# Grouped-query attention: the softmax shift moved into ScalarE's exponential, the gate as a full sigmoid, and gating and normalising in one operation per head

## The chip, the core and the metric

The kernel runs on one core of a Trainium2 chip. The metric is the device time of one execution in microseconds. Its engines are TensorE (PE in the profile; its weight loads are PEld), VectorE (DVE), ScalarE (ACT), GpSimd (POOL) and SyncE (SP), each with a queue of its own; order between them is kept by semaphores. SBUF is the working memory, PSUM the memory that TensorE writes.

## What is computed

Two decoder layers over 16 sequences of 128 tokens with 512 channels: a quantised state-space block, cross attention, a mixture of experts, grouped-query attention with a gate, latent cross attention and a feed-forward block. The change touches the grouped-query attention alone:

```python
qkv = x @ w_qkv.T
qg, k, v = jnp.split(qkv, [2 * H * D, 2 * H * D + KV * D], axis=-1)   # H, KV, D = 16, 4, 128
q, gate = jnp.split(qg, 2, axis=-1)
...
q = _rope(_layernorm(q, q_norm_w, q_norm_b), cos, sin)
k = _rope(_layernorm(k, k_norm_w, k_norm_b), cos, sin)
scores = jnp.einsum('bhqd,bhkd->bhqk', q, k) / math.sqrt(D)
scores = jnp.where(causal[None, None], scores, -jnp.inf)
attn = jax.nn.softmax(scores, axis=-1)
out = jnp.einsum('bhqk,bhkd->bhqd', attn, v)
out = out.transpose(0, 2, 1, 3).reshape(B, S, H * D)
out = out * jax.nn.sigmoid(gate)
return out @ w_o.T
```

## The kernel before

The stages run one after the other, with a barrier between them. `stage_gqa` takes 64 units: 4 sets of heads (one key/value head with its 4 query heads, `HS = 4`) times 16 sequences of 128 tokens. Unit i belongs to set i // 16 and sequence i % 16. Every matmul of a projection is made three times with bf16 halves of both operands (`split_matmul`, lines 1062 to 1064).

The work of a unit is spread over five steps. `staggered` calls, on each engine, a fixed list of parts in a fixed order; a part listed as (lag, f) works in step n on unit n - lag. On TensorE a step is: q projection (0), output projection `wo` (4), transposes of the exponentials `pT_t` (2), key and value projection `kv` (0), gate projection (1), transposes of q and k (`qT_t`, `kT_t`, L2014 and L2008, 1), transposes of the gated output `oT_t` (3), probabilities times values `pv` (2), scores with the mask added (L2022, L2023, 1). On ScalarE: exp (2), copy of q (0), tanh (2), copy of the transposed exponentials (2), copies of k and v (0), of transposed q (L1891) and k (1), and the high half of the transposed output (3). On VectorE: rotate (1), residual (4), total (2), stats (0), o_low (3), recip (2), shift (1), normalise (2).

On VectorE, `stats` makes mean and variance of five heads (the last small operation of the variance is L1963) and centres the rows (L1964). `rotate` multiplies by cosines (L1969, two tensors in SBUF), adds GpSimd's sines (L1972, the same) and scales each of five heads (L1978). `shift` takes the row maximum out of PSUM (L1931) and subtracts it (L1934). `total` sums the exponentials (L1938), `recip` doubles the sum (L1942) and inverts it (L1944). `normalise` multiplies (tanh + 1) by the product in PSUM (L1916) and then by 1 over the doubled sum (L1918, two tensors in SBUF). `o_low` (L1922) makes the low half of the transposed output.

On GpSimd, each step has the root of the variance (L1858, waits for L1963) and two sine products (L1853). In the last 8 of the 16 steps of sets 0 to 2 a piece of the next set's weights follows: a copy to bf16 (L1755) and the rest to bf16 (L1757), which waits for the copy. TensorE's q projection waits, at the first unit of a set, for all 8 pieces (`wl_ready`).

The scores lie in one PSUM bank (`b_s`), which also receives the transposed k of the next unit. So `kT_t` waits until the scores have been read. The exponentials lie in SBUF, two units deep; the gate, 1/sum and v are four units deep.

Of the kernel before, what the change touches and what calls it, by code (L numbers as in the profile page):

```python
# [10 lines left out]
ALU = mybir.AluOpType  # L11
# [1708 lines left out]
def stage_gqa(c, d):  # L1720
# [12 lines left out]
    def sem(s):  # L1733
        return c.sem("g1_" + s)

    b_q, b_kv, b_g, b_qT, b_s, b_pT, b_o, b_out = (bank(c, b) for b in range(8))
    with ExitStack() as keep:
# [23 lines left out]
        with ExitStack() as early:  # L1761
# [10 lines left out]
            def prepare(g):  # L1772
# [19 lines left out]
                for j in range(PIECES):  # L1792
# [12 lines left out]
        kT = c.sb("g1_kT", [P, P], ctx=tmp)  # L1805
        qT = c.sb("g1_qT", [P, 512], ctx=tmp)
        ex = c.sb("g1_exp", [P, 2, 512], ctx=tmp)
        mx = c.sb("g1_max", [P, 2, HS], ctx=tmp)
        sm = c.sb("g1_sum", [P, 2, HS], ctx=tmp)
        rsum = c.sb("g1_rsum", [P, 4, HS], ctx=tmp)  # L1810
        pT = c.sb("g1_pT", [P, 512], ctx=tmp)
# [4 lines left out]
            sem(x + "_psum") for x in ("q", "kv", "gate", "kT", "qT", "scores", "pT", "pv", "oT", "wo"))  # L1816
        rq, rk, v_ready, th_ready, kT_ready, qT_ready, exp_ready, pT_ready, oh_ready = (
            sem(x + "_ready") for x in ("q_raw", "k_raw", "v", "tanh", "kT", "qT", "exp", "pT", "oh"))
        vs, var_ready, xc_ready, rc_ready, rot_sum, rot_ready, mx_ready, sub_ready, sum_ready, rs_ready, go, o_ready, ol_ready, x_done = (
            sem(x) for x in ("var_steps", "var_ready", "centred", "cos_ready", "rot_sum", "rot_ready", "max_ready", "shifted_ready",  # L1820
                             "sum_ready", "rsum_ready", "o_gated", "o_ready", "ol_ready", "x_done"))
        rs_sin, rstd_ready, sum2 = sem("sin_ready"), sem("rstd_ready"), sem("sum_doubled")

        def setw(w, i):
            return at(w, (i // NT) % 2)
# [4 lines left out]
        with nc.Block() as block:  # L1830
# [33 lines left out]
            @block.scalar  # L1864
            def _(act):
                def q_copy(i, s):
                    act.wait_ge(q_ps, i + 1)
                    wait(act, rc_ready, i - 1)
                    wait(act, rs_sin, (i - 1) * 2)
                    act.activation(raw[:, s, 0:512], b_q, ACT.Copy).then_inc(rq, 1)  # L1870

                def kv_copy(i, s):
                    act.wait_ge(kv_ps, i + 1)
                    wait(act, pv_ps, i - 3)
                    act.activation(raw[:, s, 512:], b_kv[:, 0:DH1], ACT.Copy).then_inc(rk, 1)
                    act.activation(at(v, i % 4), b_kv[:, DH1:2 * DH1], ACT.Copy).then_inc(v_ready, 1)

                def tanh(i, s):
                    act.wait_ge(g_ps, i + 1)
                    wait(act, go, i - 3)  # L1880
                    act.activation(at(th, i % 4), b_g, ACT.Tanh, scale=0.5).then_inc(th_ready, 1)

                def kT_copy(i, s):
                    act.wait_ge(kT_ps, i + 1)
                    wait(act, s_ps, i)
                    act.activation(kT[:], b_s[:, 0:P], ACT.Copy).then_inc(kT_ready, 1)

                def qT_copy(i, s):
                    act.wait_ge(qT_ps, i + 1)
                    wait(act, s_ps, i)  # L1890
                    act.activation(qT[:], b_qT, ACT.Copy).then_inc(qT_ready, 1)  # L1891

                def exp(i, s):
                    act.wait_ge(sub_ready, i + 1)
                    act.activation(ex[:, s, :], ex[:, s, :], ACT.Exp, scale=scale).then_inc(exp_ready, 1)

                def pT_copy(i, s):
                    act.wait_ge(pT_ps, i + 1)
                    wait(act, pv_ps, i)
                    act.activation(pT[:], b_pT, ACT.Copy).then_inc(pT_ready, 1)  # L1900

                def o_high(i, s):
                    act.wait_ge(oT_ps, i + 1)
                    wait(act, wo_ps, i)
                    act.activation(oh[:], b_out, ACT.Copy).then_inc(oh_ready, 1)

                staggered(act, U, [(2, exp), (0, q_copy), (2, tanh), (2, pT_copy), (0, kv_copy), (1, qT_copy), (1, kT_copy),
                                   (3, o_high)], peel=4)

            @block.vector  # L1910
            def _(dve):
                def normalise(i, s):
                    dve.wait_ge(pv_ps, i + 1)
                    dve.wait_ge(th_ready, i + 1)
                    wait(dve, oT_ps, i)
                    dve.scalar_tensor_tensor(o[:], at(th, i % 4), 1.0, b_o, ALU.add, ALU.mult).then_inc(go, 1)  # L1916
                    dve.wait_ge(go, i + 1)
                    dve.tensor_tensor(heads(o[:]), heads(o[:]), spread(at(rsum, i % 4), DH1), ALU.mult).then_inc(o_ready, 1)  # L1918

                def o_low(i, s):  # L1920
                    dve.wait_ge(oh_ready, i + 1)
# [7 lines left out]
                def shift(i, s):  # L1929
                    dve.wait_ge(s_ps, i + 1)  # L1930
                    dve.tensor_reduce(mx[:, s, :], heads(b_s), AX.X, ALU.max).then_inc(mx_ready, 1)  # L1931
                    dve.wait_ge(mx_ready, i + 1)
                    wait(dve, pT_ps, i - 1)
                    dve.tensor_tensor(heads(ex[:, s, :]), heads(b_s), spread(mx[:, s, :], P), ALU.subtract).then_inc(sub_ready, 1)  # L1934

                def total(i, s):
                    dve.wait_ge(exp_ready, i + 1)
                    dve.tensor_reduce(sm[:, s, :], heads(ex[:, s, :]), AX.X, ALU.add).then_inc(sum_ready, 1)  # L1938

                def recip(i, s):  # L1940
                    dve.wait_ge(sum_ready, i + 1)
                    dve.tensor_scalar(sm[:, s, :], sm[:, s, :], 2.0, None, ALU.mult).then_inc(sum2, 1)  # L1942
                    dve.wait_ge(sum2, i + 1)
                    dve.reciprocal(at(rsum, i % 4), sm[:, s, :]).then_inc(rs_ready, 1)  # L1944

                def stats(i, s):
# [38 lines left out]
            def _(pe):  # L1985
# [18 lines left out]

                def kT_t(i, s):
                    pe.wait_ge(rot_ready, (i + 1) * H5)
                    wait(pe, sub_ready, i)
                    pe.transpose(b_s[:, 0:P], rot[:, s, 512:], c.ident_f[:]).then_inc(kT_ps, 1)  # L2008

                def qT_t(i, s):  # L2010
# [12 lines left out]
                    pe.matmul(b_s, c.ident_b[:], flat(mask[:]), start=False, stop=True, skip_group_check=True).then_inc(s_ps, 1)  # L2023

                def pT_t(i, s):
                    pe.wait_ge(exp_ready, i + 1)
                    wait(pe, pT_ready, i)
                    for h in range(HS):
                        hh = slice(h * P, (h + 1) * P)
                        ins = pe.transpose(b_pT[:, hh], ex[:, s, hh], c.ident_f[:])  # L2030
                    ins.then_inc(pT_ps, 1)

                def pv(i, s):
                    pe.wait_ge(pT_ready, i + 1)
                    pe.wait_ge(v_ready, i + 1)
                    wait(pe, go, i)
                    for h in range(HS):
                        hh = slice(h * P, (h + 1) * P)
                        ins = pe.matmul(b_o[:, hh], pT[:, hh], at(v, i % 4), start=True, stop=True)
                    ins.then_inc(pv_ps, 1)  # L2040

                def oT_t(i, s):
                    pe.wait_ge(o_ready, i + 1)
                    wait(pe, x_done, i)
                    for h in range(HS):
                        hh = slice(h * P, (h + 1) * P)
                        ins = pe.transpose(b_out[:, hh], o[:, hh], c.ident_f[:])
                    ins.then_inc(oT_ps, 1)
# [630 lines left out]
```

## Time and profile before

| | |
|---|---|
| median of 3 runs | 3871.68 us (3870.98 to 3871.88) |
| the profiled execution | 3870.51 us, its span 3868.8 us |
| mean granted TensorE clock | 0.921 |
| busy over the span | PE 3244.1 us (84%), DVE 2858.2 (74%), ACT 1533.1 (40%), POOL 1769.6 (46%) |
| the stage, 1671 to 2531 us (860 us) | PE 815.56 us, DVE 730.45, ACT 256.53, POOL 317.23; clock 0.98 |

The profile is one execution. Its page gives the busy time of each engine, the span in 40 slices, the DMA queues, the chain of work that ended last and the costliest groups of instructions. Further views of the same trace are a table of busy time by windows, the waits (which engine and line waited for which), a timeline in order of time, and single lines with their durations. Each row of a timeline gives the start in us from the span's beginning, the time until the last of the merged instructions ended, engine, line and operation with output and inputs, the count, and in brackets the idle time before it with what ended it. Recorded times of instructions of one engine overlap a little, since they are pipelined: the next starts before the last has ended. For POOL they are rough.

### The profile page before, as it was taken

What the parts mean: (1) busy time and instruction counts of PE and PEld (TensorE: products, weight loads), DVE (VectorE), ACT (ScalarE), POOL (GpSimd) and SP (SyncE); (2) the same over time, 40 slices, a digit from 0 to 9 for tenths busy, and PEclk for the clock granted to TensorE, in tenths of its full rate; (3) what the DMA queues carried; (4) which work ended last, traced back from release to release, by engine and by line L of the source; (5) the groups of instructions that cost most, each with busy time, mean ns of one, the idle gap of its engine ahead of it and who ended that gap; (6) DMA issues with size and microseconds to landing.
All of it is one profiled execution on the core that took longest, in us unless ns stands there. A gap on an engine that the chain in (4) does not pass through costs nothing. (4 is left out here: it accounts for less than half of the span.)

```text
span 3868.8 us, 61974 instructions
## 1 busy us (share of the span) xinstructions
PE 3244.1 (84%) x17538; PEld 2011.6 (52%) x17538; DVE 2858.2 (74%) x4632; ACT 1533.1 (40%) x2546; POOL 1769.6 (46%) x1168
## 2 busy tenths in 40 slices
PE   3389973899898446789898989959999999978999
PEld 1168841688575423356565656625555555544444
DVE  5789967899776563579888888866777777775555
ACT  3577735677343121133232323334444444432111
POOL 1289932899311045244344342206665666641221
PEclk9689986899899568889999999979999999998999
DMA  3100011000201163210101000020000000000001
GB/s 123 44 1 0 0 44 44 1 0 0 60 19 39 75 211 80 91 39 1 38 0 38 0 0 0 0 87 17 17 8 16 16 16 16 8 19 25 24 24 43
DMA packets 56662, 124.52 MB, mean 32 GB/s; under 512 B 9580, under 2 KB 19292, under 8 KB 53888
## 3 DMA queue, kind: packets, MB, share of 16 engines
q1 hardware_dynamic: 50368, 113.64, 8.3%
q0 software_dynamic: 3920, 8.44, 1.1%
q10 hardware_dynamic: 2288, 1.34, 0.1%
q8 instruction: 48, 0.79, 0.1%
q14 instruction: 38, 0.31, 0.0%
HBM read 102.76 MB, written 20.64 MB: 32 GB/s over the span
## 5 line engine op out<-in xcount | busy, mean ns | idle before, releaser
L709 DVE TENSOR_TENSOR_SCAN X<-wq_in,pair 128x1024 f32<-128x1024 f32 x256 | 562.4, 2264 | 49.5 <-ACT wq_in L674 24.5
L751 POOL TENSOR_TENSOR X<-X,cbc 128x1024 f32<-128x1024 f32 x256 | 539.8, 2137 | 22.8 <-DVE X L709 19.9
L803 PE MATMUL pair<-X,ident_f 128*128 128x256 f32 x2048 | 486.8, 381 | 14.4 <-POOL X L751 14.4
L803 PEld LDWEIGHTS pair<-X,ident_f 128*128 128x128 f32 x2048 | 371.5, 191 | 64.6 <-POOL X L751 19.9
L674 ACT ACTIVATE wq_in<-dt,A 128x508 f32 (+1 forms) x512 | 325.3, 707 | 131.7 <-DVE X L709 131.5
L2331 POOL TENSOR_TENSOR l_yl<-l_A,l_yh 128x512 bf16<-128x512 f32 x192 | 222.1, 1157 | 275.4 <-ACT l_yh L2298 275.4
L1858 POOL TENSOR_TENSOR g_rstd<-g_var,minus_half 128x5 f32<-128x5 f32 x64 | 102.2, 1597 | 518.6 <-DVE g_var L1963 518.6
L1062 PE MATMUL pair<-g_wh,g_zh 128*128 (+2 forms) x768 | 267.3, 348 | 24.8 <-POOL g_wl L1757 23.0
L2360 DVE SCALAR_TENSOR_TENSOR X<-pair,l_rsum,X 128x512 f32 (+1 forms) x256 | 190.4, 746 | 106.4 <-PE pair L1064 106.4
L1063 PE MATMUL pair<-g_wl,g_zh 128*128 (+2 forms) x768 | 267.1, 348 | 0.0
L1064 PE MATMUL pair<-g_wh,g_zl 128*128 (+2 forms) x768 | 267.1, 348 | 0.0
L2325 POOL TENSOR_TENSOR l_A<-l_A,l_B 128x512 f32<-128x512 f32 x192 | 241.1, 1270 | 53.2 <-DVE l_B L2351 53.1
L792 PE MATMUL pair<-b_diag,dtuT 128*128 128x256 bf16 x1024 | 156.9, 277 | 13.8 <-DVE X L709 11.4
L1156 PE MATMUL pair<-ident_f,n_z 128*128 128x128 f32 x256 | 63.4, 402 | 101.3 <-DVE n_z L1123 101.2
L1062 PE MATMUL pair<-ff_zh,ff_wh 128*128 (+1 forms) x352 | 134.5, 382 | 1.8 <-PEq L1079 1.8
L2351 DVE TENSOR_TENSOR l_A<-pair,l_tab 128x512 f32<-128x512 f32 x192 | 131.5, 685 | 5.6 <-POOL l_yl L2331 1.6
L1063 PE MATMUL pair<-ff_zl,ff_wh 128*128 (+1 forms) x352 | 134.5, 382 | 0.0
L1064 PE MATMUL pair<-ff_zh,ff_wl 128*128 (+1 forms) x352 | 134.4, 382 | 0.0
L2494 POOL TENSOR_TENSOR ff_wh<-ff_wf,zero 128x1536 bf16<-128x1536 f32 x11 | 30.2, 2748 | 227.4 <-PE pair L1064 227.3
L2351 DVE TENSOR_TENSOR l_B<-pair,l_tab 128x512 f32<-128x512 f32 x192 | 130.9, 682 | 3.3 <-PE pair L1064 3.3
L792 PEld LDWEIGHTS pair<-b_diag,dtuT 128*128 128x128 bf16 x1024 | 99.6, 99 | 57.8 <-DVE X L709 15.5
L1853 POOL TENSOR_TENSOR g_rs<-g_raw,g_wsin 128x320 f32<-128x320 f32 x128 | 126.3, 1005 | 0.0
(415 smaller groups left out, 8343.3 us busy)
## 6 DMA issues: line engine op xcount, KB each, us to landing
l_wf<-in_w_latent SPq DMA_DIRECT2D x16, 768.0 KB, 4.2
g_wf<-in_w_qkv SPq DMA_DIRECT2D x4, 2560.0 KB, 8.9
ff_wf<-in_ff_w SPq DMA_DIRECT2D x11, 768.0 KB, 4.3
cbc<-c_rows SPq DMA_DIRECT2D x8, 1024.0 KB, 7.4
ex_wf<-in_ex_w SPq DMA_DIRECT2D x8, 1024.0 KB, 5.9
ex_kept<-kept_counts SPq DMA_DIRECT2D x7, 1024.0 KB, 8.0
expert_sums<-moe_zeros SPq DMA_DIRECT2D x1, 4864.0 KB, 14.7
w_in_f<-in_w_in SPq DMA_DIRECT2D x1, 4096.0 KB, 13.4
```

The costliest lines, as they stand in the source:

```text
L674: ins = act.activation(out[:, :, n, 1:], src[:, :, 1:], ACT.Exp, scale=col(at(c.A, i), nq * SN + n))
L709: dve.tensor_tensor_scan(hst[:, k % RING, :], a, PR[k % 2][:], 0.0, ALU.mult, ALU.add).then_inc(h_ready, 1)
L751: g.tensor_tensor(hst[:, k % RING, :], hst[:, k % RING, :], cbc[:, nq, b0 * SN * P:(b0 + 2) * SN * P], ALU.mult).then_inc(hc_ready, 1)
L792: ins = pe.matmul(out[:, :, hh * HP:(hh + 1) * HP], dtuT[:, s, (b0 + b) * 2 + hh, :], bdiag[:, b0 + b, hh, nq * SN:(nq + 1) * SN, :], star ...
L803: ins = pe.matmul(out, c.ident_f[:], src[:, :, n, :], start=False, stop=(nq == NST // SN - 1 and p == 1 and n == SN - 1))
L1062: pe.matmul(out, lh, rh, start=start, stop=False)
L1063: pe.matmul(out, lh, rl, start=False, stop=False)
L1064: return pe.matmul(out, ll, rh, start=False, stop=stop)
L2325: g.tensor_tensor(A[:, n, :], A[:, n, :], B[:, n, :], ALU.add).then_inc(y_ready, 1)
L2331: g.tensor_tensor(yl[:, s * NQC + n, :], A[:, n, :], yh[:, s * NQC + n, :], ALU.subtract).then_inc(yl_ready, 1)
L2351: ins = dve.tensor_tensor(rows(buf[:, chunk, :]), src, repeated(tab[:, which, chunk, :], 4), ALU.mult)
L2360: dve.scalar_tensor_tensor(xt, b_out[j % 2], at(rsum, i % 4)[:, j:j + 1], xt, ALU.mult, ALU.add).then_inc(x_done, 1)
```

## The change

On ScalarE, the exponential reads the scores from PSUM and takes minus the scaled maximum as its bias, which is one number per row and head; so it is made in four operations of 128 columns. The subtraction on VectorE goes, and a negation of the 128x4 maxima comes in its place. The gate becomes 0.5 tanh(x/2) + 0.5 by a second ScalarE operation, so the sum need not be doubled. Gating and normalising become one operation per head, (product x 1/sum) x gate. The waits follow: `exp_ready` and `go` count four to a unit, `kT_t` waits for the exponentials, which now read the bank, and the negation waits until the exponentials of two units before have read theirs.

```diff
-        mx = c.sb("g1_max", [P, 2, HS], ctx=tmp)
+        mx, nmx = (c.sb("g1_" + n, [P, 2, HS], ctx=tmp) for n in ("max", "neg_max"))
...
                 def tanh(i, s):
                     act.wait_ge(g_ps, i + 1)
-                    wait(act, go, i - 3)
-                    act.activation(at(th, i % 4), b_g, ACT.Tanh, scale=0.5).then_inc(th_ready, 1)
+                    wait(act, go, (i - 3) * HS)
+                    act.activation(at(th, i % 4), b_g, ACT.Tanh, scale=0.5).then_inc(tanh_ready, 1)
+                    act.wait_ge(w_in, 32)
+                    act.wait_ge(tanh_ready, i + 1)
+                    act.activation(at(th, i % 4), at(th, i % 4), ACT.Copy, scale=0.5, bias=0.5).then_inc(th_ready, 1)
...
                 def exp(i, s):
-                    act.wait_ge(sub_ready, i + 1)
-                    act.activation(ex[:, s, :], ex[:, s, :], ACT.Exp, scale=scale).then_inc(exp_ready, 1)
+                    act.wait_ge(nmx_ready, i + 1)
+                    wait(act, pT_ps, i - 1)
+                    for h in range(HS):
+                        hh = slice(h * P, (h + 1) * P)
+                        act.activation(ex[:, s, hh], b_s[:, hh], ACT.Exp, bias=nmx[:, s, h:h + 1], scale=scale).then_inc(exp_ready, 1)
...
                     wait(dve, oT_ps, i)
-                    dve.scalar_tensor_tensor(o[:], at(th, i % 4), 1.0, b_o, ALU.add, ALU.mult).then_inc(go, 1)
-                    dve.wait_ge(go, i + 1)
-                    dve.tensor_tensor(heads(o[:]), heads(o[:]), spread(at(rsum, i % 4), DH1), ALU.mult).then_inc(o_ready, 1)
+                    dve.wait_ge(rs_ready, i + 1)
+                    for h in range(HS):
+                        hh = slice(h * DH1, (h + 1) * DH1)
+                        dve.scalar_tensor_tensor(o[:, hh], b_o[:, hh], at(rsum, i % 4)[:, h:h + 1], at(th, i % 4)[:, hh],
+                                                 ALU.mult, ALU.mult).then_inc(go, 1)
...
                     dve.wait_ge(mx_ready, i + 1)
-                    wait(dve, pT_ps, i - 1)
-                    dve.tensor_tensor(heads(ex[:, s, :]), heads(b_s), spread(mx[:, s, :], P), ALU.subtract).then_inc(sub_ready, 1)
+                    wait(dve, exp_ready, (i - 1) * HS)
+                    dve.tensor_scalar(nmx[:, s, :], mx[:, s, :], -scale, None, ALU.mult).then_inc(nmx_ready, 1)
...
                 def recip(i, s):
                     dve.wait_ge(sum_ready, i + 1)
-                    dve.tensor_scalar(sm[:, s, :], sm[:, s, :], 2.0, None, ALU.mult).then_inc(sum2, 1)
-                    dve.wait_ge(sum2, i + 1)
                     dve.reciprocal(at(rsum, i % 4), sm[:, s, :]).then_inc(rs_ready, 1)
...
                 def kT_t(i, s):
                     pe.wait_ge(rot_ready, (i + 1) * H5)
-                    wait(pe, sub_ready, i)
+                    wait(pe, exp_ready, i * HS)
```

The other waits on `exp_ready`, `go` and `o_ready` (in `total`, `pT_t`, `pv`, `oT_t`) are recounted in the same way.

## Rows read from the trace of the kernel before

**Rows 1.** Table by windows: window, length, busy (count) per engine, TensorE clock, DMA.
```profile
2390.00:2480.00 90.00, 90.00 (x571) 58.95 (x570) 74.08 (x206) 29.36 (x66) 27.18 (x23) 1.00 0.00 0
```

**Rows 2.** Waits of the stage, 1671 to 2531: total us, times, longest.
```profile
PE pair L1062 <- POOL g_wl L1757: 23.0, 3, 7.7
```

**Rows 3.** Timeline of two steps without weight splitting: start, us, engine, line.
```profile
2101.02 0.69 DVE L1931 TENSOR_REDUCE g_max<-pair 128x4 f32<-128x512 f32 x1
...
2110.06 0.17 DVE L1963 SCALAR_TENSOR_TENSOR g_var<-g_var 128x5 f32<-128x5 f32 x1
...
2110.34 0.60 PE L2014 MATMUL pair<-ident_f,g_rot 128*128 128x128 f32 x4
...
2113.32 0.38 PE L1062 MATMUL pair<-g_wh,g_zh 128*128 x1
...
2113.52 0.69 DVE L1931 TENSOR_REDUCE g_max<-pair 128x4 f32<-128x512 f32 x1
```

**Rows 4.** Timeline of one step in which GpSimd splits a piece of weights.
```profile
2037.34 0.17 DVE L1963 SCALAR_TENSOR_TENSOR g_var<-g_var 128x5 f32<-128x5 f32 x1
...
2038.75 0.16 DVE L1942 TENSOR_SCALAR g_sum<-g_sum 128x4 f32<-128x4 f32 x1
...
2039.20 0.66 DVE L1931 TENSOR_REDUCE g_max<-pair 128x4 f32<-128x512 f32 x1
2039.24 1.96 POOL L1853 TENSOR_TENSOR g_rs<-g_raw,g_wsin 128x320 f32<-128x320 f32 x2
...
2041.17 1.67 POOL L1755 TENSOR_TENSOR g_wh<-g_wf,zero 128x896 f32 x1
2041.22 2.17 DVE L1918 TENSOR_TENSOR g_o<-g_o,g_rsum 128x512 f32<-128x512 f32 x1
...
2043.02 2.12 POOL L1757 TENSOR_TENSOR g_wl<-g_wf,g_wh  x1 [0.17 <-POOL g_wh L1755]
...
2043.32 2.50 DVE L1969 TENSOR_TENSOR g_rc<-g_raw,g_wcos 128x640 f32<-128x640 f32 x1
...
2045.94 0.83 DVE L1972 TENSOR_TENSOR g_rc<-g_rc,g_rs 128x640 f32<-128x640 f32 x1
...
2046.81 1.40 DVE L1978 SCALAR_TENSOR_TENSOR g_rot<-g_rc,g_rstd,g_rbias 128x128 f32<-128x128 f32 x5
...
2051.12 0.17 DVE L1963 SCALAR_TENSOR_TENSOR g_var<-g_var 128x5 f32<-128x5 f32 x1
```

**Rows 5.** Timeline about the change from weight set 0 to 1.
```profile
1791.36 0.60 ACT L1891 ACTIVATE g_qT<-pair 128x512 f32<-128x512 f32 x1 [2.50 <-PE pair L2014]
...
1868.10 2.11 POOL L1757 TENSOR_TENSOR g_wl<-g_wf,g_wh  x1 [0.17 <-POOL g_wh L1755]
...
1870.56 0.61 PE L1062 MATMUL pair<-g_wh,g_zh 128*128 x1 [7.67 <-POOL g_wl L1757]
...
1874.97 0.38 PE L1064 MATMUL pair<-g_wh,g_zl 128*128 x1
...
1882.75 0.60 ACT L1891 ACTIVATE g_qT<-pair 128x512 f32<-128x512 f32 x1 [2.50 <-PE pair L2014]
```

**Rows 6.** Timeline of the stage's second step, both engines.
```profile
1687.41 2.55 POOL L1853 TENSOR_TENSOR g_rs<-g_raw,g_wsin 128x320 f32<-128x320 f32 x2
...
1688.17 0.92 DVE L1969 TENSOR_TENSOR g_rc<-g_raw,g_wcos 128x640 f32<-128x640 f32 x1
```

**Rows 7.** Timeline of another step: GpSimd's sines and a small VectorE operation.
```profile
2099.55 1.96 POOL L1853 TENSOR_TENSOR g_rs<-g_raw,g_wsin 128x320 f32<-128x320 f32 x2
...
2100.37 0.22 DVE L1942 TENSOR_SCALAR g_sum<-g_sum 128x4 f32<-128x4 f32 x1
```

**Rows 8.** Single lines of the program: ns min/median/max, first and last start.
```profile
L2360 DVE SCALAR_TENSOR_TENSOR X<-pair,l_rsum,X x256: 736/745/753, 2647.1 to 3463.7; 128x512 f32 x108, 128x512 f32<-128x512 f32 x20
...
L656 ACT ACTIVATE skip_diag<-ident_f,d_high x16: 386/392/398, 199.0 to 946.8; 128x128 bf16<-128x128 f32 x16
...
L1757 POOL TENSOR_TENSOR g_wl<-g_wf,g_wh x8: 1942/1946/1949, 1637.2 to 1664.1; 128x896 bf16<-128x896 f32 x8
```

More of the change, by code:

```diff
@@ L1818, in stage_gqa @@
             sem(x + "_ready") for x in ("q_raw", "k_raw", "v", "tanh", "kT", "qT", "exp", "pT", "oh"))
[L1819 to L1822, printed above, removed]
+        vs, var_ready, xc_ready, rc_ready, rot_sum, rot_ready, mx_ready, sum_ready, rs_ready, go, ol_ready, x_done = (
+            sem(x) for x in ("var_steps", "var_ready", "centred", "cos_ready", "rot_sum", "rot_ready", "max_ready",
+                             "sum_ready", "rsum_ready", "o_gated", "ol_ready", "x_done"))
+        rs_sin, rstd_ready, tanh_ready, nmx_ready = sem("sin_ready"), sem("rstd_ready"), sem("tanh_half_ready"), sem("neg_max_ready")
         def setw(w, i):
@@ L1932, in shift @@
                     dve.wait_ge(mx_ready, i + 1)
-                    wait(dve, pT_ps, i - 1)
-                    dve.tensor_tensor(heads(ex[:, s, :]), heads(b_s), spread(mx[:, s, :], P), ALU.subtract).then_inc(sub_ready, 1)
+                    wait(dve, exp_ready, (i - 1) * HS)
+                    dve.tensor_scalar(nmx[:, s, :], mx[:, s, :], -scale, None, ALU.mult).then_inc(nmx_ready, 1)
                 def total(i, s):
-                    dve.wait_ge(exp_ready, i + 1)
+                    dve.wait_ge(exp_ready, (i + 1) * HS)
                     dve.tensor_reduce(sm[:, s, :], heads(ex[:, s, :]), AX.X, ALU.add).then_inc(sum_ready, 1)
@@ L2025, in pT_t @@
                 def pT_t(i, s):
-                    pe.wait_ge(exp_ready, i + 1)
+                    pe.wait_ge(exp_ready, (i + 1) * HS)
                     wait(pe, pT_ready, i)
@@ L2035, in pv @@
                     pe.wait_ge(v_ready, i + 1)
-                    wait(pe, go, i)
+                    wait(pe, go, i * HS)
                     for h in range(HS):
@@ L2042, in oT_t @@
                 def oT_t(i, s):
-                    pe.wait_ge(o_ready, i + 1)
+                    pe.wait_ge(go, (i + 1) * HS)
                     wait(pe, x_done, i)
```

## The prediction, made before the changed kernel ran

> **What bounds the kernel now.** The change lies in one stage, grouped-query attention, 860 us of the 3868.8. I read it in this order. The table by windows comes first: between 2390 and 2480 us TensorE is busy 90.00 of 90 us at full granted clock, VectorE 74, ScalarE 29 [rows 1]. The timeline of such a step gives its length, from one maximum (L1931) to the next 12.50 us [rows 3]. There TensorE is the bound and what VectorE saves is worth nothing. Then the timeline of a step in which GpSimd also splits a piece of the next weights: from L1963 to L1963 it takes 13.78 us, with VectorE working without a gap [rows 4]. 24 of the 64 steps are such (8 pieces for each of 3 weight sets). Last the change of set. TensorE waits for GpSimd's last piece, 23.0 us in three waits [rows 2], and after such a wait its matmuls start 0.43 us apart in place of 0.215, the lower of its two clock levels (1.2 and 2.4 GHz): 11 starts take 4.41 us, not 2.37, so 2.04 us more [rows 5]. From one q-transpose copy to that six steps on, 91.39 us go by where 75.0 would [rows 5]: 16.4 us too many, 49 over three sets. That is all that this change can reach.
>
> Now the why of the 13.78. I count from the start of L1963 (the variance, which releases GpSimd) as zero. GpSimd runs the root, the two sines from +1.90, L1755 from +3.83 to +5.50, L1757 from +5.68 to +7.80 [rows 4]. VectorE's L1918 starts 0.05 after L1755, takes 2.17, and ends 0.55 after it; L1969 takes 2.50 and ends 0.68 after L1757 [rows 4]. Both read two tensors in SBUF. They wait until GpSimd's instruction is over. L1972 follows 0.12 later, L1978 0.87 after that, and from L1978 to the next L1963 it is 4.31 [rows 4]. So the step is a loop, and GpSimd is in it: 7.80 + 0.68 + 0.12 + 0.87 + 4.31 = 13.78.
>
> **Part by part.** *Steps without splitting (40).* Removed on VectorE: the subtraction (0.6), the doubling with its wait (L1942 to L1931 is 0.45, one slot of 0.10 remains: 0.35), the two gating operations (1.3). Added: a negation of 128x4, some 0.15, and four head operations of 128 elements, which I price by L1978 (five take 1.40, 0.28 apiece [rows 4]): 1.1. VectorE is 1.0 us shorter, ScalarE longer by a Copy of 0.6 and by the exponential in four, with a bias by pointer: L656, 128 wide with a scale by pointer, takes 0.39 [rows 8], so at most 4 x 0.39 = 1.6 for 0.63. ScalarE goes from 33% to about 45%. The p-transposes that wait for the exponential come after 24 matmuls of 0.215 us (q, wo), 5.2 us after q starts at 2113.32 [rows 3]; the exponential is now done at 2113.52 + 0.7 + 0.2 + 1.6 = 2116.0, 2.5 us before. TensorE hides all this, and the cost and the gain are both 0. If that cover were gone, the ScalarE side would cost 1.6 us a step.
>
> *Steps with splitting.* L1918 is gone, so L1969 can take its place behind L1755. L1972 would then be what is caught behind L1757, and its 0.87 leaves the loop. But L1757 itself is held back by the VectorE operation that slips in: in the stage's second step the sines take 2.55 where 1.96 is usual, with an L1969 issued in the first of the pair [rows 4, 6]: 0.59 later. Alone L1757 takes 1.95 [rows 8].
> The new negation is a tensor_scalar from SBUF to SBUF. The doubling, of the same shape, took 0.22 in place of 0.16 when issued at 2100.37 into the first sine, which ends about 2100.53, and ended with it [rows 7]. I take it that it waits for GpSimd. The maximum starts at the latest of two times: when VectorE is free (1.41 + 0.10 = +1.5) and when the scores are there (+3.46 in a step that isn't late [rows 3], earlier by the lateness).
> First piece, lateness 0: maximum +3.4, negation +4.1, caught by L1755 until 5.50; four heads until 6.6; L1969 then meets L1757, which now ends at 5.68 + 1.95 = 7.63. Next L1963 at 7.63 + 5.98 = 13.61, so 1.11 late.
> Later pieces: the negation comes at +3.0 or before, waits for a sine only, and is done by 3.9 at the latest (by 2.95 when 1.8 or more late). L1755 moves to 3.90 to 5.57. The heads end at 4.0 to 5.0, L1969 is caught by L1755 and ends at 6.25, L1757 starts at 5.57 + 0.59 = 6.16 and ends at 8.11, L1972 ends 0.68 later. The next L1963 comes at 8.11 + 0.68 + 0.12 + 4.31 = 13.22: 0.72 late. Lateness reaches TensorE only through the q-transposes, due 12.78 after L1963 (2110.34 less the zero of the step before) [rows 3], and through the set change.
> Set change: TensorE resumes 0.35 after L1757 [rows 5], so at 8.46, where 3.26 is undelayed [rows 3]: 5.20. Per set: 1.11 + 6 x 0.72 + 5.20 + 2.04 = 12.7. The same sum for the kernel now is 7 x 1.28 + (8.15 - 3.26) + 2.04 = 15.9, against 16.4 measured. I take 16.4 - 12.7 = 3.7 a set: 11.2 us in all.
>
> *A rule against the change.* One 512-wide gating operation becomes four of 128. L1978's five start 0.26 us apart and each shows 0.35 (1.40 less four starts), so here the fixed part overlaps [rows 4]. The Trainium skill (VectorE: DVE Perf Modes, The TRN2 errata) says that operations with SBUF sources pay a fixed latency each, and advises tiles of 512 or more. Unoverlapped, by the row, the heads would cost 1.4 and not 1.1; L1969 would still fall into L1755, and the sum stays 11.2.
>
> **The rivals.**
> *Free negation or early heads.* If the negation is not held, or the heads are done by 3.8, L1969 gets in between the sines and L1755: L1755 ends at 6.16, L1972 follows it, L1757 ends at 6.16 + 0.59 + 1.95 = 8.70, and L1978 is the one caught, as if started at 8.56. Loop 12.87. Per set 1.11 + 0.72 + 5 x 0.37 + 5.79 + 2.04 = 11.5: gain 4.9 a set, 14.7 in all, 3857.0. For it: the margin is 0.1 us (heads done at 4.0, L1755 at 3.90).
> *Negation always caught by L1755.* If GpSimd wins between the second sine and L1755, each step is like the first: 7 x 1.11 + 4.72 + 2.04 = 14.5, gain 5.7 in all, 3866.0. Against it: in the second step VectorE got in between two sines back to back [rows 6].
> *The lock no longer matters* (all split steps fall to 12.50): 4.89 + 2.04 a set, gain 28, 3843. Against it: GpSimd's chain stays in the loop.
> *Slower: the head operations are caught too.* Each reads the gate from SBUF, with 1/sum as a pointer scalar in SBUF, and the product from PSUM. If that counts as two SBUF reads, GpSimd regains its turn after each: heads one and two end after L1755 and L1757, three, four and L1969 follow unhindered at 7.7, L1969 ends near 9.1, L1972 at 10.0: loop 10.1 + 4.31 = 14.4, 1.9 late a step. Per set 7 x 1.9 + 4.9 + 2.04 = 20.2, 3.8 more than now: 3883. It decides as soon as a head operation shows more than about 1 us. Against it: L2360 has just this form (PSUM, pointer and tensor in SBUF), runs beside a busy GpSimd in another stage, and never takes more than 0.753 in 256 [rows 8].
> The Trainium skill (SBUF — State Buffer, Who interferes with whom) says that a VectorE instruction with two SBUF inputs contends with a GpSimd one that reads SBUF, that tensor_scalar may use the shared pair as well, and that whichever is issued first blocks the other. The trace agrees for L1918 and L1969 (2.17 and 2.50 us). It leaves the heads free and favours the held negation.
>
> **How the numbers follow.** The profiled execution took 3870.51 (span 3868.8), the median of the runs is 3871.68; a difference goes on either alike. The forecast is 3871.7 - 11.2 = 3860.5. Chances: this case 0.50, free negation or early heads 0.22, always caught 0.14, lock no longer matters 0.04, slower or another mishap 0.10. Range: from 3852, somewhat under the second case, to 3868, somewhat over the third. A measurement of this kernel can tell about 0.2% (7.7 us) from no change, so the line is 3864: faster is the first, second and fourth case less 0.06 for mis-sized terms, 0.70; the same is 0.22, slower 0.08.
>
> **What would show it.** In the profile after: steps without splitting still 12.50 long. In split steps, L1969 of about 2 us or less ending with L1755, L1972 (now 0.83) near 2 us and ending 0.7 after L1757; from L1963 to L1963 13.2. The negation over 0.16 us where a sine or L1755 runs. Head operations of some 0.35, never 1 us. GpSimd's last L1757 ending 8.1 after its L1963, three waits of TensorE of about 8 us each, and 12.7 us too many from step 10 to 16 of a set. Wrong would be: a table load within the loop on ScalarE, TensorE waits in the other 40 steps, or L1978 as the operation that is caught.

## The result, and the profile after

The changed kernel took 3851.39 us (median of 5 runs, 3848.64 to 3851.73), the kernel before, measured beside it on the same chip, 3871.68 us. The ratio is 0.9946, with a 95% interval of 0.9931 to 0.996. So 20.3 us were gained where 11.2 were forecast, and 3851.39 lies 0.6 us under the range. The profiled execution took 3848.64 us (span 3846.9), against 3870.51 (3868.8).

First, where the 21.9 us of difference between the two spans lie. The table cuts both by starts of single lines of the program (its own line numbers before).

| from, to | before | after |
|---|---|---|
| start, first copy of q (L1870) | 1674.1 | 1672.4 |
| to the last residual of the stage (L1927) | 856.4 | 843.1 |
| to the last of the latent keys' low halves (L2135) | 20.3 | 20.2 |
| to the first maximum of the latent stage (L2369) | 73.4 | 71.7 |
| to its first update of X (L2360) | 22.9 | 21.3 |
| to its last | 816.6 | 816.9 |
| to the first product of the feed-forward stage (L2559) | 59.2 | 55.8 |
| to its last addition (L2571) | 338.2 | 338.1 |

The stage itself gives 13.3 us. Stages behind it, whose code is unchanged, give 6.6. The 1.7 ahead of it are chance: the code ahead of the stage is the same in all kernels of this case, and one line of it (L1628) starts between 1569.4 and 1575.5 us in their traces.

The waits of TensorE in the stage, 1660 to 2520 us, in the kernel after: total us, times, longest. It is the row of [rows 2] again.

```profile
PE pair L1062 <- POOL g_wl L1757: 24.0, 3, 8.0
PE pair L2020 <- DVE g_rot L1984: 2.7, 4, 2.0
...
PE pair L2036 <- ACT g_exp L1901: 0.5, 2, 0.3
```

In the kernel before, the row of the transposes of q was this one:

```profile
PE pair L2014 <- DVE g_rot L1978: 16.8, 17, 2.0
```

The three waits for GpSimd are no shorter, and none new of any size has come. What has gone is what TensorE lost in the steps ahead of each of them, where it waited for the scaled q and k at the end of VectorE's work of a step: 16.8 us in 17 waits before, 2.7 in 4 now. One wait of 2.0 us at the start of the stage is in both. The timeline of the kernel after shows it: first the set change of [rows 5], then split steps of the next set, one of them (from 2003.07) with what [rows 4] showed.

```profile
1790.66 0.60 ACT L1894 ACTIVATE g_qT<-pair 128x512 f32<-128x512 f32 x1 [2.58 <-PE pair L2020]
...
1856.39 0.17 DVE L1969 SCALAR_TENSOR_TENSOR g_var<-g_var 128x5 f32<-128x5 f32 x1
...
1862.06 2.25 POOL L1757 TENSOR_TENSOR g_wl<-g_wf,g_wh  x1 [0.17 <-POOL g_wh L1755]
...
1864.66 0.60 PE L1062 MATMUL pair<-g_wh,g_zh 128*128 x1 [8.02 <-POOL g_wl L1757]
...
1869.75 0.45 PE L1062 MATMUL pair<-g_wh,g_oh 128*128 x1
1870.03 0.38 PE L1063 MATMUL pair<-g_wl,g_oh 128*128 x1
...
1877.38 0.60 ACT L1894 ACTIVATE g_qT<-pair 128x512 f32<-128x512 f32 x1 [2.58 <-PE pair L2020]
...
1976.48 0.17 DVE L1969 SCALAR_TENSOR_TENSOR g_var<-g_var 128x5 f32<-128x5 f32 x1
...
1990.01 0.17 DVE L1969 SCALAR_TENSOR_TENSOR g_var<-g_var 128x5 f32<-128x5 f32 x1
...
2003.07 0.17 DVE L1969 SCALAR_TENSOR_TENSOR g_var<-g_var 128x5 f32<-128x5 f32 x1
...
2004.98 1.97 POOL L1853 TENSOR_TENSOR g_rs<-g_raw,g_wsin 128x320 f32<-128x320 f32 x2
2005.77 0.24 DVE L1942 TENSOR_SCALAR g_neg_max<-g_max 128x4 f32<-128x4 f32 x1
...
2006.11 1.13 DVE L1925 SCALAR_TENSOR_TENSOR g_o<-pair,g_rsum,g_tanh 128x128 f32<-128x128 f32 x4
2006.90 1.68 POOL L1755 TENSOR_TENSOR g_wh<-g_wf,zero 128x896 f32 x1
2007.15 2.12 DVE L1975 TENSOR_TENSOR g_rc<-g_raw,g_wcos 128x640 f32<-128x640 f32 x1
...
2008.76 2.26 POOL L1757 TENSOR_TENSOR g_wl<-g_wf,g_wh  x1 [0.17 <-POOL g_wh L1755]
...
2009.39 2.31 DVE L1978 TENSOR_TENSOR g_rc<-g_rc,g_rs 128x640 f32<-128x640 f32 x1
...
2011.73 1.40 DVE L1984 SCALAR_TENSOR_TENSOR g_rot<-g_rc,g_rstd,g_rbias 128x128 f32<-128x128 f32 x5
...
2016.04 0.17 DVE L1969 SCALAR_TENSOR_TENSOR g_var<-g_var 128x5 f32<-128x5 f32 x1
...
2029.11 0.17 DVE L1969 SCALAR_TENSOR_TENSOR g_var<-g_var 128x5 f32<-128x5 f32 x1
```

From q copy to q copy over six steps it is 86.72 us, 11.7 more than 75.0, where it was 16.4 [rows 5]; over three sets 35.0 against 49.2 (16.4, 15.7 and 17.1). That is 14.2 us, and less 1.0 lost in two of the first steps it is 13.2 of the 13.3. The split step is what [rows 4] became: the scaling of the output has gone, the cosine product (L1975) has taken its place behind L1755, the product with the sines added (L1978) is the operation caught behind L1757, ending 0.68 after it. From variance to variance it takes 13.53 us for the first piece of a set (1976.48 to 1990.01), then 13.06 or 13.07 and 12.97 by turns.

Single lines of the kernel after: engine, operation, count, ns min/median/max, first and last start.

```profile
L1925 DVE SCALAR_TENSOR_TENSOR g_o<-pair,g_rsum,g_tanh x256: 331/342/353, 1696.8 to 2506.3; 128x128 f32<-128x128 f32 x128
...
L1942 DVE TENSOR_SCALAR g_neg_max<-g_max x64: 169/170/1245, 1685.9 to 2500.6; 128x4 f32<-128x4 f32 x64
...
L1901 ACT ACTIVATE g_exp<-pair,g_neg_max x256: 359/368/380, 1686.8 to 2501.6; 128x128 f32<-128x128 f32 x128
...
L1884 ACT ACTIVATE g_tanh<-g_tanh x64: 629/630/639, 1689.0 to 2502.5; - x56, 128x512 f32<-128x512 f32 x8
```

The table by windows has this for the place of [rows 1]:

```profile
2380.00:2470.00 90.00, 89.42 (x548) 57.61 (x558) 69.33 (x216) 38.00 (x96) 24.71 (x21) 1.00 0.00 0
```

No head operation is ever held: 0.353 us is the longest of 256. The negation is, up to 1.245 us. In steps without splitting TensorE stays the bound, VectorE has fallen from 74.08 to 69.33 of 90 us and ScalarE risen from 29.36 to 38.00, as the forecast had it in kind.

### The profile page after: what moved, and what is told of

Same layout as the page of the kernel before. It is cut to its first block and busy times, and to the rows that moved or that the text cites. A ratio compares the mean times of both kernels' runs of the same rounds, so it can differ in the third digit from the quotient of the medians.

```text
span 3846.9 us, 62510 instructions
## 1 busy us (share of the span) xinstructions
PE 3223.1 (84%) x17285; PEld 2011.7 (52%) x17538; DVE 2800.4 (73%) x4696; ACT 1606.1 (42%) x2802; POOL 1771.4 (46%) x1168
## 5 line engine op out<-in xcount | busy, mean ns | idle before, releaser
L1062 PE MATMUL pair<-g_wh,g_zh 128*128 (+2 forms) x738 | 256.4, 347 | 28.5 <-POOL g_wl L1757 24.0
L1901 ACT ACTIVATE g_exp<-pair,g_neg_max 128x128 f32<-128x128 f32 x256 | 73.2, 369 | 173.3 <-DVE g_neg_max L1942 173.3
L2273 ACT ACTIVATE l_hkh<-pair 128x512 bf16<-128x512 f32 x64 | 38.2, 597 | 220.3 <-PE pair L1064 220.3
```

Of the source, the lines that this page charges most:

```text
L1062: pe.matmul(out, lh, rh, start=start, stop=False)
```

## The experiments

**The two halves of the change, one at a time.** The first keeps subtraction and single exponential, and takes the gate's half:

```diff
-                    act.activation(at(th, i % 4), b_g, ACT.Tanh, scale=0.5).then_inc(th_ready, 1)
+                    act.activation(at(th, i % 4), b_g, ACT.Tanh, scale=0.5).then_inc(tanh_ready, 1)
+                    ...
+                    act.activation(at(th, i % 4), at(th, i % 4), ACT.Copy, scale=0.5, bias=0.5).then_inc(th_ready, 1)
...
-                    dve.scalar_tensor_tensor(o[:], at(th, i % 4), 1.0, b_o, ALU.add, ALU.mult).then_inc(go, 1)
-                    ...
+                    for h in range(HS):
+                        ...
+                        dve.scalar_tensor_tensor(o[:, hh], b_o[:, hh], at(rsum, i % 4)[:, h:h + 1], at(th, i % 4)[:, hh],
```

> The gate as a full sigmoid and one gating operation per head, but the subtraction on VectorE and the exponential in one piece as before. Theory A (the gain comes from taking one of the two operations with two SBUF inputs out of the split steps, so that the cosine product is caught behind GpSimd's first weight operation and the sine sum behind the second): this half has nearly the whole gain of the stage. A split step takes about 13.0 us from variance to variance, as in the changed kernel, and the excess from step 10 to 16 of a set is about 12 us against 16.4. Time about 3852 to 3858, the spread being what the later, unchanged stages do. Theory B (the gain is VectorE busy time saved, wherever it stands): VectorE saves here about 0.5 of the 1.0 us, so about half of the 14 us that the stage gave, 3864.

Measured: 3850.92 us (4 runs), ratio 0.9951 (0.9934 to 0.9967), the stage 842.3 us. In the stage the gate's half alone gives 14.1 us, no less than both halves. The time is 1.1 us under the range of theory A; theory B, by which VectorE's saved time counts wherever it stands, had 3864 and fell. Its timeline, the fifth split step of a set:

```profile
2028.34 0.17 DVE L1966 SCALAR_TENSOR_TENSOR g_var<-g_var 128x5 f32<-128x5 f32 x1
...
2030.25 1.97 POOL L1853 TENSOR_TENSOR g_rs<-g_raw,g_wsin 128x320 f32<-128x320 f32 x2
...
2031.14 1.12 DVE L1922 SCALAR_TENSOR_TENSOR g_o<-pair,g_rsum,g_tanh 128x128 f32<-128x128 f32 x4
2032.17 0.82 DVE L1972 TENSOR_TENSOR g_rc<-g_raw,g_wcos 128x640 f32<-128x640 f32 x1
2032.18 2.35 POOL L1755 TENSOR_TENSOR g_wh<-g_wf,zero 128x896 f32 x1
2033.11 2.10 DVE L1975 TENSOR_TENSOR g_rc<-g_rc,g_rs 128x640 f32<-128x640 f32 x1
2034.70 2.25 POOL L1757 TENSOR_TENSOR g_wl<-g_wf,g_wh  x1 [0.17 <-POOL g_wh L1755]
2035.24 2.91 DVE L1981 SCALAR_TENSOR_TENSOR g_rot<-g_rc,g_rstd,g_rbias 128x128 f32<-128x128 f32 x5
...
2041.06 0.17 DVE L1966 SCALAR_TENSOR_TENSOR g_var<-g_var 128x5 f32<-128x5 f32 x1
```

This is the rival of the early heads, in another kernel than the one it was written for: the four head operations start 2.80 us after the variance (3.04 in the kernel after, behind the held negation), the cosine product gets in ahead of L1755 (0.82 us, not held), and the scaling is caught. The step takes 12.72 us; that rival's sum was 12.87. It is so in five of the eight split steps of a set. In the first three the head operations start later, at +4.71, +3.68 and +3.12 in the first set, the cosine product comes behind L1755 and is held, and the steps take 13.53, 13.06 and 12.97 us as with both halves. And what the shorter steps win comes back in part at the change of set, where TensorE now waits 25.5 us in the three waits, not 24.0: over three sets 34.4 us are too many here, against 35.0. The Trainium skill (SBUF — State Buffer, Who interferes with whom) says that whichever of the two engines issues first blocks the other; the trace agrees, L1755 shows 2.35 us here and 1.68 where nothing is ahead of it.

The second takes the exponential's half alone:

```diff
-                    act.activation(ex[:, s, :], ex[:, s, :], ACT.Exp, scale=scale).then_inc(exp_ready, 1)
+                    for h in range(HS):
+                        ...
+                        act.activation(ex[:, s, hh], b_s[:, hh], ACT.Exp, bias=nmx[:, s, h:h + 1], scale=scale).then_inc(exp_ready, 1)
...
-                    dve.tensor_tensor(heads(ex[:, s, :]), heads(b_s), spread(mx[:, s, :], P), ALU.subtract).then_inc(sub_ready, 1)
+                    dve.tensor_scalar(nmx[:, s, :], mx[:, s, :], -scale, None, ALU.mult).then_inc(nmx_ready, 1)
```

> The shift as bias of four exponentials and the negation, but tanh, the doubled sum and the two gating operations as before. Theory A: the second gating operation still has two SBUF inputs and still contends, so three operations share GpSimd's two gaps; it may slip in between the sines and the first weight operation, and then a split step takes about 13.5 us. The stage gains 2 to 5 us in all: 3867 to 3870. Theory B: VectorE saves 0.45 us a step here, about half of the stage's 14 us: 3864.

Measured: 3863.22 us (10 runs), ratio 0.9978 (0.9969 to 0.9988); the stage 852.8 us, 3.6 less. The time lies outside theory A's range and beside theory B's 3864, but by luck: the stage gains what A said, 2 to 5 us and not 7, and its split steps take 13.52 and 13.42 us by turns (14.14 the first), as A said. The rest of its gain lies behind the stage, where the two stretches from the latent keys to the first update of X are 1.4 and 1.7 us shorter. Its split step, in the timeline:

```profile
2040.70 0.77 DVE L1921 TENSOR_TENSOR g_o<-g_o,g_rsum 128x512 f32<-128x512 f32 x1
2040.88 2.12 POOL L1755 TENSOR_TENSOR g_wh<-g_wf,zero 128x896 f32 x1
2041.39 2.30 DVE L1972 TENSOR_TENSOR g_rc<-g_raw,g_wcos 128x640 f32<-128x640 f32 x1
...
2043.81 2.30 DVE L1975 TENSOR_TENSOR g_rc<-g_rc,g_rs 128x640 f32<-128x640 f32 x1
```

With some 0.4 us less ahead of it, the scaling of the output now slips in before L1755 (0.77 us, where it was held 2.17 [rows 4]). The gains don't add: 14.1 and 3.6 us of stage alone, 13.3 together. With the gate's half one held operation is gone and, from the fourth split step of a set on, the cosine product slips in too; with both halves it no longer does, since the negation is held ahead of it.

**What all the splitting costs.** No weights of sets 1 to 3 are loaded or split; every set uses those of set 0. Once on the kernel before, once on the kernel after:

```diff
-                for g in range(1, SETS):
-                    sp.wait_ge(wl_ready, g * PIECES)
-                    load_set(sp, g)
...
-            return at(w, (i // NT) % 2)
+            return w[:, 0, :]
```

> The kernel before without loads and splits of the weights of sets 1 to 3; all sets use those of set 0. Bound of what the split steps and the changes of set cost: all 60 steady steps take 12.50 us, no change of set is seen, and the time falls by 49 us to 3822 (3815 to 3826 with what the later stages do).

> The changed kernel, likewise without loads and splits of the weights of sets 1 to 3; all sets use those of set 0. Theory A (the change works in the split steps only): the stage is as long as that of the kernel before without splits, within 2 us, and the whole time differs from it only by what later stages do, 0 to 7 us. Theory B (VectorE time saved counts in all steps): it is shorter by a further 0.2 us a step, 12 us.

Measured: 3821.32 us (4 runs), ratio 0.9861, stage 805.6 us; and 3817.90 us (4 runs), ratio 0.9856, stage 808.2 us. Without the splitting the change makes the stage 2.6 us longer, where at most 2 had been expected. So nothing of it helps outside the split steps. Of the 2.6 us, 1.0 are two of the first steps, which take 10.15 us each in place of 9.66, and 1.5 the end of the stage, 18.2 in place of 16.7. The end is a matter of TensorE's clock: behind the same last wait of 1.42 us for VectorE the granted clock is 0.67 over 2.5 us with the change and 1.00 without it. With the splitting both kernels show the longer end (18.4 before, 18.2 after), so this part is no cost of the change.

**Is the negation held because its width is even?** The maxima and their negation were made five wide, the fifth being zero.

```diff
-        mx, nmx = (c.sb("g1_" + n, [P, 2, HS], ctx=tmp) for n in ("max", "neg_max"))
+        mx, nmx = (c.sb("g1_" + n, [P, 2, H5], ctx=tmp) for n in ("max", "neg_max"))
```

> The changed kernel with the negation made five wide (the fifth column is a zero that nobody reads). The five-wide small operations of the statistics never showed a hold by GpSimd. Theory H (the four-wide negation is held because of its form): the negation takes 0.17 us in every split step, not up to 1.2; the heads come up to 0.6 us earlier, the cosine product gets in between GpSimd's sines and its first weight operation, and the scaling of the heads of q and k becomes the operation that is caught. By my sum a split step then takes 12.87 us against 13.02, and the time falls by 0 to 4 us: 3848 to 3851. Rival: width does not matter, the negation is held as before, 3851.

Measured: 3850.59 us (4 runs), ratio 0.9936 (0.9919 to 0.9952), the stage 844.4 us. The timeline:

```profile
2022.32 1.96 POOL L1853 TENSOR_TENSOR g_rs<-g_raw,g_wsin 128x320 f32<-128x320 f32 x2
2022.61 0.74 DVE L1942 TENSOR_SCALAR g_neg_max<-g_max 128x5 f32<-128x5 f32 x1
```

Five wide it is held just the same, and the split steps take 13.53, 13.07 and 12.97 us as with four, so the idea fell. The Trainium skill (VectorE: DVE Perf Modes, Mode 2×_2P) lets a tensor_scalar use both ports for an odd dimension as well where source and destination are equal in it, as here; by that rule five wide is no different from four, and the trace agrees (0.74 us in both where a sine runs).

**The gain behind the stage.** The short norm loops on VectorE (L146, 16 operations of one line) are the same code before and after. A row gives start, us, engine, line and count; the kernel before:

```profile
2552.55 11.69 DVE L146 BATCH_NORM_STATS2 ln_stats<-X  x16 [1.02 <-PEq L2108]
...
3466.19 0.69 DVE L146 BATCH_NORM_STATS2 ln_stats<-X  x1 [1.74 <-PEq L137]
...
3467.18 10.30 DVE L146 BATCH_NORM_STATS2 ln_stats<-X  x15 [0.29 <-issue]
...
3488.05 1.00 DVE L1123 TENSOR_SCALAR n_z<-X,ln_mean,ln_rstd 128x512 f32<-128x512 f32 x2
```

The kernel after:

```profile
2537.04 9.59 DVE L146 BATCH_NORM_STATS2 ln_stats<-X  x16 [0.62 <-PEq L2114]
...
3448.09 9.59 DVE L146 BATCH_NORM_STATS2 ln_stats<-X  x16 [1.74 <-PEq L137]
...
3463.16 5.55 DVE L1123 TENSOR_SCALAR n_z<-X,ln_mean,ln_rstd 128x512 f32<-128x512 f32 x2
```

In the latent stage the loop is 2.1 us shorter. In the feed-forward stage it is 1.7 shorter, and the small operations behind it meet GpSimd's splitting differently: the first normalising operation starts 15.1 us after the loop's start, not 21.9, but is held longer (5.55 against 1.00 us), and at the first product of the stage 3.4 us are left. What differs is where the loop's instructions lie: the change adds 27 to VectorE's stream ahead of it. So the kernel before got 54 waits that are already met, 27 instructions, at the end of VectorE's work in the stage, and the kernel after 10 more.

```diff
+                for _ in range(54):
+                    dve.wait_ge(x_done, U)
```

> The kernel before, with 27 satisfied waits at the end of VectorE's queue in the attention stage, which move all later VectorE code to just where it lies in the changed kernel. The stage itself stays (excess 16.4 us per set). Theory P (the rest of the gain is where the short loop of layer-norm statistics falls in the instruction stream): the loops of the next two norms take 9.59 us for 16, as in the changed kernel, not 11.69 and 11.0, and the time falls by 3 to 7 us less about 1 us for the waits: 3865 to 3870. Theory Q (the later stages gained for another reason, such as the time at which they start or chance): 3872 to 3873, the loops unchanged.

> The changed kernel with 5 satisfied waits at the end of VectorE's queue in the stage, so that the two later norm loops lie 32 instructions after their place in the kernel before. Theory P with a period that divides 32 instructions: the loops are slow again (11.69 and 11.0 us for 16) and the time rises by 3 to 7 us, to 3855 to 3858. If the period is longer, or by theory Q, the time stays within 1 us of the changed kernel, 3851 to 3852, and the loops take 9.59.

Measured: 3867.76 us (10 runs), ratio 0.9994 (0.9984 to 1.0003), which by itself can't be told from no change; and 3850.80 us (4 runs), ratio 0.9949 (0.9932 to 0.9965). The trace of the first decides. VectorE's stream alone was lengthened, by the 27 instructions of the waits and, in the trace, one branch behind them, and:

```profile
2553.57 9.59 DVE L146 BATCH_NORM_STATS2 ln_stats<-X  x16 [0.64 <-PEq L2110]
...
3464.82 9.59 DVE L146 BATCH_NORM_STATS2 ln_stats<-X  x16 [1.74 <-PEq L137]
```

The waits cost 3.0 us where they stand (20.3 became 23.3), and the two later stretches fell by 2.8 and 3.0 us (73.4 to 70.6, 59.2 to 56.2). The loops' pace hangs on their place in the instruction stream, and not on the time at which they start: in three kernels of this case whose VectorE stream is that of the kernel before, the first loop starts at 2504.2, 2523.7 and 2561.0 us, and the loops take 11.69 and 11.29 us in each. In the slow loops it is the loop's own instructions between the operations (L145) that take longer: a turn of them takes 0.73 us in the latent stage and 0.69 in the feed-forward stage, and 0.49 in the fast loops, where the operations start 0.59 to 0.60 apart. With the five waits in the kernel after both loops stay at 9.59. These too brought a branch with them, so that the loops lay 33 and not 32 instructions behind their place in the kernel before: whether a place 32 further on is slow again was not tested. The exponential's half alone has one loop fast and one slow (9.59 and 11.04). Which places are slow stays open.

A third stretch, from 22.9 to 21.3 us, is not explained by it. TensorE waits 2.49 us for GpSimd in both kernels, and behind that wait the granted clock falls in one and not in the other. Table by windows, the kernel before, 5 us that begin 1.0 us after the wait's end:

```profile
2640.00:2645.00 5.00, 5.00 (x20) 2.29 (x19) 0.90 (x2) 1.53 (x4) 1.53 (x2) 0.73 0.41 147
```

The kernel after, the same stretch of the work:

```profile
2623.20:2628.20 5.00, 5.00 (x27) 2.54 (x26) 1.29 (x2) 2.26 (x5) 2.28 (x3) 1.00 0.43 151
```

20 matmuls at 0.73 of the clock against 27 at 1.00. The change adds 58 instructions to ScalarE's stream, so this place was tried too, in the kernel before:

```diff
+                for _ in range(116):
+                    act.wait_ge(w_in, 32)
```

> The kernel before, with 116 waits that are already met ahead of ScalarE's loop of this stage, which make 58 instructions there, as many as the change adds on ScalarE; VectorE's stream is as before. It asks whether the fall of TensorE's clock in the latent stage (22.9 us with the fall, 21.3 without it) follows the place of ScalarE's instructions. Theory A (it does, since every kernel with a longer ScalarE stream has 21.3): that stretch takes 21.3 us and the norm loops of VectorE keep 11.69 and 11.0 us, and the time is 1.6 us shorter plus what the waits cost (0 to 4 us at the stage's start). Rival B (it follows the moment at which the stretch begins, or VectorE's place): 22.9 us here too, and the time is that of the kernel before plus 0 to 4 us.

Measured: 3872.60 us (10 runs), ratio 1.0002 (0.9993 to 1.0012), and the stretch takes 23.0 us. That theory fell. Nor is it VectorE's place: the kernel before with 27 waits shows 23.0 as well, and the gate's half alone shows 23.0 with its pieces in steps 8 to 15 and 21.3 with them two steps earlier (below), where the streams of both engines are the same. What makes the clock fall there in some kernels and not in others stays open, and with it 1.6 us of the gain.

**Pieces two steps earlier.** The set change costs most because TensorE waits at once for the last piece. On the kernel after, the eight pieces were moved to steps 6 to 13 of a set:

```diff
-                    return lambda i, par: piece(s, i - (s - 1) * NT - PIECES, s % 2)
+                    return lambda i, par: piece(s, i - (s - 1) * NT - PIECES + 2, s % 2)
...
-                          + [(0, next_weights(s), (lambda s: lambda i: (s - 1) * NT + PIECES <= i < s * NT)(s)) for s in range(1, SETS)],
-                          peel=4, cuts=[x for s in range(1, SETS) for x in ((s - 1) * NT + PIECES, s * NT)])
+                          + [(0, next_weights(s), (lambda s: lambda i: (s - 1) * NT + PIECES - 2 <= i < s * NT - 2)(s)) for s in range(1, SETS)],
+                          peel=4, cuts=[x for s in range(1, SETS) for x in ((s - 1) * NT + PIECES - 2, s * NT - 2)])
```

> The changed kernel with each set's weights split two steps earlier (steps 6 to 13 of a set, not 8 to 15). If the loop through GpSimd's queue and the wait at the change of set are what is left of the excess, the three waits of 8 us and the slow matmuls after them (2.04 us each) go, the split steps stay at 13.0 us, and two undelayed steps take up part of the lateness: 3851 less 3 x 9 to 10 us, 3822 to 3826. If the next set's loads or the last use of the old weights hold the pieces back, less is won.

Measured: 3823.53 us (4 runs), ratio 0.9871 (0.9854 to 0.9887). The stage takes 812.0 us, 3.8 more than with no splitting at all. Of the 31.1 us by which it is shorter than in the kernel after, 1.7 are the end of the stage again, where the clock does not fall in this kernel (16.5 against 18.2). The same edit was then made to the kernel before, and to the gate's half alone.

> The kernel before, with the eight pieces of each next set of weights worked in steps 6 to 13 of the set instead of steps 8 to 15 (condition and cuts moved by two steps, nothing else). It asks what the change is worth where the set change no longer waits at once for the last piece. Theory A (the gain of the change is the shorter split step of GpSimd and VectorE, 13.78 us against about 13.0): eight split steps still take 8 x 13.78 = 110.2 us where TensorE's own steps take 8 x 12.50 = 100, so TensorE still falls behind by about 10 us less the 2.5 us that stand between it and VectorE, some 7.5 us in each of three sets, over the 3821.3 us that this kernel takes without any pieces: 3844 us (3838 to 3850), and the change is worth 20 us here as well (3823.5 with it). Rival B (the cost of the set change was the wait for the last piece, and any kernel is rid of it by starting two steps earlier): 3822 to 3828, and the change is worth no more than 4 us here.

> The half of the change that concerns the gate (full sigmoid, gating and normalising in one operation per head), with the shift and its subtraction as before, and the pieces in steps 6 to 13 of a set. Theory A (the loop of VectorE and GpSimd decides: 12.72 us with the gate half alone, 13.0 with both): eight steps are 101.8 us against 100, which the slack takes in, so this kernel shows steps of 12.50 throughout: 3819 to 3824 us, at or a little under the 3823.5 of both halves with early pieces. Rival B (with the subtraction back, VectorE's scaling product is caught for 2.91 us and the scores' subtraction delays the probabilities, so the step is no shorter than with both halves): 3824 to 3830 us.

Measured: 3844.63 us (4 runs), ratio 0.9930 (0.9913 to 0.9946), stage 829.2 us; and 3816.85 us (4 runs), ratio 0.9859 (0.9842 to 0.9875), stage 808.7 us. In the first the waits of TensorE show where the time went, once the set change is out of the way:

```profile
PE pair L2014 <- DVE g_rot L1978: 19.8, 20, 2.0
```

In 20 steps it waits for the scaled q and k at the end of VectorE's loop, 19.8 us together. The longer loop is a cost of its own, and the change is worth 21.1 us here too (3844.63 less 3823.53; the kernel before, measured beside each, took 3872.54 and 3874.03); the rival, that any kernel is rid of it by starting earlier, fell. The gate's half with early pieces came out 2 us under its expected range. Its stage is 3.3 us shorter than that of both halves with early pieces: a loop of 12.72 us, unlike one of 13.02, nearly disappears in the slack. From one q-transpose copy to that sixteen steps on, over each change of set, 0.2, 0.5 and 0.3 us are too many here, and 1.7, 2.1 and 1.8 with both halves. It is the fastest by its median, though its interval and that of both halves overlap, so that by the medians alone the two are not told apart.

## Why the prediction was right and wrong

**Right.** Only the split steps gave anything in the stage; no table load came into the loop; the head operations with the product in PSUM are not held (0.353 us at most); the negation is held; the cosine product takes the output scaling's place and the sum with the sines is the one caught; TensorE's waits stay three of about 8 us.

**The term that was missing.** The step that failed is "That is all that this change can reach": the sum had no term for the stages behind the changed one, since their code is the same. They gave 6.6 us in the trace, 5.1 of them in the two stretches whose norm loops hang on their place. With 6.6 less the forecast would have been 3853.9, 2.5 us off and within its range. The stage itself gave 13.3 us for the 11.2 forecast: 3.0 more in the two terms that follow, 1.0 less in the steps costed at nothing.

**The lateness of the split steps.** It was forecast at 1.11 + 6 x 0.72 = 5.43 us a set, and is 4.14: 1.03 for the first piece, 3.11 for the other six. Three parts of the loop of 13.22 were each a little long. L1755 was to start at +3.90, because the negation gets ahead of it; it starts at +3.83 (2006.90 less 2003.07), as before. L1757 was to end at +8.11 and ends at +7.95. L1984 was to follow L1978's end by 0.12 and follows by 0.03.

The same figure for the kernel before was read too low, since one step stood for all. The step of [rows 4] takes 13.78, the one ahead of it 13.90 (2037.34 less 2023.44). Its variance stands in the timeline of the kernel before; the matmul above it is the 14th after the set change of [rows 5].

```profile
1875.40 0.38 PE L1063 MATMUL pair<-g_wl,g_oh 128*128 x1
...
2023.44 0.17 DVE L1963 SCALAR_TENSOR_TENSOR g_var<-g_var 128x5 f32<-128x5 f32 x1
```

The seven steps ahead of a set change take 96.89 us by their variances, 9.39 too many, where the prediction had 7 x 1.28 = 8.96. That is nearly all of the 0.5 us a set that its sum for the kernel before fell short of the measured 16.4. The forecast took its 3.7 from the measured 16.4 and the worked 12.7; like with like its two sums differ by 3.2, further from what was found.

**The set change.** TensorE resumes at +8.27 (1864.66 less 1856.39), 5.01 late, where 5.20 was forecast. The low clock behind the wait costs more than before: 13 starts take 5.37 us (1864.66 to 1870.03), 4.84 in the kernel before (1870.56 to 1875.40), where 13 x 0.215 is 2.80. That is 2.57 in place of 2.04, and TensorE had stood still for 8.02 us in place of 7.67. The sum is now 4.14 + 5.01 + 2.57 = 11.72 us a set, and the trace has 11.72; the forecast had 12.7. At the first set change of the kernel before it was 9.39 and 7.0 (4.9 of delay, 2.04 of low clock), so the whole saving lies in the steps ahead, and the set change itself costs 0.6 us more than before. Of the saving, 3.7 us a set were forecast and 4.7 found, 3.0 us over three sets.

**The steps costed at nothing.** Two of the first steps have no output projection yet that hides the exponential. There TensorE waits for it (L2036, 0.5 us in two waits, in the rows of TensorE's waits above), and they take 0.49 us more each, 1.0 us in all. The exponential's half alone shows the same two waits and 10.15 us. The gate's half has 9.98 us for another reason, the second gate operation on ScalarE, for which TensorE waits 0.15 us in each.

**The rivals.** Early heads had 0.22 because its margin was 0.1 us. It did not come here, but it is what the gate's half does by itself in five of eight split steps, where the cosine product starts at the same time as L1755 within 0.01 us. The one on the slower side needed head operations of over 1 us and none came near.

## What to carry to other kernels

Where VectorE and GpSimd hold each other up, write the order of both engines' operations in one split step on one axis and ask which operation sits in front of each long one: removing the one that was caught only moves the next in its place, and what is gained is the part of that next operation that was already in the loop. Take the halves of a change singly: here the gate's half gave all that both gave, and with the set change out of the way the other half made the stage 3.3 us longer. And take a gain in untouched code behind the change as a thing to be tested, by adding the same number of instructions without the change.

## What the runs showed that was not expected

A loop of 16 identical operations takes from 9.59 to 11.69 us on VectorE, with only instructions that do nothing put ahead of it. An unheld VectorE operation between two of GpSimd (0.82 us) lengthens GpSimd's next by 0.67 (2.35 against 1.68). Four exponentials of 128 columns with the bias by pointer take 1.14 us together, 0.368 each, so their fixed parts overlap; with 4 x 0.39 the prediction had bounded them by 1.6.
